# Text encoder before a joint attention block: value tiles by group, up units moved, start and end of the text part rearranged

### What does this kernel compute?

```python
h = tok_emb[input_ids] + pos_emb[position_ids][None]
ext_mask = (1.0 - attention_mask)[:, None, None, :] * finfo.min
scale = 1.0 / sqrt(16)
for i in range(5):
    q, k, v = split(h @ c_attn_w[i] + c_attn_b[i], 3)      # per head
    w = einsum('bhqd,bhkd->bhqk', q, k) * scale
    w = w * causal + -10000.0 * (1.0 - causal) + ext_mask
    a = einsum('bhqk,bhkd->bhqd', softmax(w), v)
    n = layernorm(h + a @ c_proj_w[i] + c_proj_b[i], ln1_w[i], ln1_b[i])
    m = gelu(n @ c_fc_w[i] + c_fc_b[i]) @ mlp_proj_w[i] + mlp_proj_b[i]
    h = layernorm(n + m, ln2_w[i], ln2_b[i])
# then: joint = concat(image, h); joint += rel_attention(norm(joint)); joint += ffn(norm(joint))
```

### Which lines change?

- Values: five tiles of up to 128 rows a group (table `VALUE_AT`) in place of eight of 77. VectorE writes a tile into `v_out` (three buffers), and DMAs on the SyncE queue copy its rows to the items' places in `v_tok`.
- Up units of items 2, 3, 6 and 7 stand right behind the weighted sums on TensorE; the others keep their place.
- VectorE scales the weighted sums (`attend`) ahead of the keys' copies, and the second norm of item 6 ahead of the last keys. The factor of the scores goes from the keys into the causal mask's constant.
- Start: position rows and token rows are gathered and added tile by tile, and the second layer's weights are loaded after the gathers.
- End of the text: the preparation of the relative-position weights moves into the last text items (`PREP_AT`), the last three embedding tiles are interleaved with the position scores of joint item 0, and the joint loop starts at -1. Position buffers of the joint part are doubled (`pos_out[n % 2]`).

```diff
+VALUE_AT = {0: (0, 2), 2: (0, 3), 3: (0, 4), 6: (1, 0), 7: (1, 1)}
+UP_FIRST = (2, 3, 6, 7)
-            (1, 1): (12, 13), (1, 2): (14, 15), (1, 3): (16, 17), (1, 4): (18, 19, 20)}
+            (1, 1): (12, 13), (1, 2): (14, 15), (1, 3): (16, 17)}
-PREP_TURNS = {1: 3, 3: 4}
+PREP_AT = {(1, 0): (0, 1), (1, 1): (2, 3), (1, 2): (4, 5)}
+EMBED_LAST = 18
...
-        steps = range(-3, B)
+        steps = range(-1, B)
...
+            def move_value(n):                                   # SyncE
+                s, i = n // G, n % G
+                need(sp, pv_ps, 0, n - RING + 1)
+                for j, p0, k, r0 in value_pieces(i):
+                    need(sp, v_sb, s, j + 1)
+                    sp.dma_start(v_tok[r0:r0 + k, n % RING, :, :].rearrange("p h e -> p (h e)"),
+                                 v_out[p0:p0 + k, (NTL * s + j) % 3, :, :].rearrange("p h e -> p (h e)")).then_inc(v_in[n % RING].sem, 16)
...
             def weighted(n):                                     # TensorE
-                pe.wait_ge(v_sb.sem, min(n + 3, G * STEPS))
+                value_moved(pe, n)
+                pe.wait_ge(v_sb.sem, valued_by[(n + 3) // G, (n + 3) % G])
...
-            def value(s, i):
+            def value(s, j, n):
+                m, l = tile_rows(j), s // GROUPS
+                cols, out = slice(128 * j, 128 * j + m), bank[4][0:m, 0:D]
...
+                need(pe, aT_sb, 0, min(n - 2, G * STEPS))
+                need(pe, v_sb, s, j)
+                mm(out, hT[:, s % 2, 0, cols], wa[:, l % 2, A_V:A_V + D], start=True, stop=False)
+                mm(out, hT[:, s % 2, 1, cols], wa[:, l % 2, A_V + D:A_V + 2 * D], start=False, stop=True).then_inc(v_ps.sem, 1)
...
                     if 0 <= n - 3 < G * STEPS:
                         weighted(n - 3)
+                    if i in UP_FIRST and is_group(t - 1):
+                        up(t - 1, UP_AT[i])
                     if i in PROJECT_AT and is_group(t + PROJECT_AT[i][0]):
                         project(t + PROJECT_AT[i][0], PROJECT_AT[i][1])
...
-                    if is_group(t):
-                        value(t, i)
+                    if i in VALUE_AT and is_group(t + VALUE_AT[i][0]):
+                        value(t + VALUE_AT[i][0], VALUE_AT[i][1], n)
...
-                    if i in UP_AT and is_group(t - 1):
+                    if i in UP_AT and i not in UP_FIRST and is_group(t - 1):
                         up(t - 1, UP_AT[i])
...
                     if is_group(t):                              # VectorE
                         mask_scores(t, i)
+                    if 0 <= n - 3 < G * STEPS:
+                        attend(n - 3)
                     if i == 1 and is_group(t):
                         keys(t, 1)
                     if i == 5 and is_group(t + 1):
                         keys(t + 1, 0)
-                    if 0 <= n - 3 < G * STEPS:
-                        attend(n - 3)
```

More of the change, by code:

```diff
@@ L226, in early_fusion @@
         last_ps, q_last_sb, k_last_sb = sig("last_ps", 2), sig("q_last_sb", 4), sig("k_last_sb", 4)
-        v_ps, v_sb = sig("v_ps", G), sig("v_sb", G)
+        v_ps, v_sb = sig("v_ps", NTL), sig("v_sb", NTL)
+        v_in = [sig(f"v_in{r}", 16) for r in range(RING)]
         s_ps, masked, biased, maxed, expd = (sig("s_ps", G), sig("masked", G), sig("biased", G), sig("maxed", G),
@@ L265, in early_fusion, with embedded @@
                         transposed[which, t + lag, j] = len(transposed)
+        valued_by, count = {}, 0
+        for t in range(-1, STEPS + 2):
+            for i in range(G):
+                valued_by[t, i] = count
+                count += i in VALUE_AT and is_group(t + VALUE_AT[i][0])
+        def embedded(s, j):
+            return j + 1 if s == 0 else NTL + s
         def turn_bank(which, j):
@@ L271, in tile_rows, with embed_bank @@
             return min(128, GT - 128 * j)
+        def embed_bank(e):
+            return e % 2 if e < 16 else 6 - e % 2
         def embed_rows(e):
@@ L289, in early_fusion, with value_pieces, items_of, value_moved @@
         text_pieces = [sum(len(pieces(g * GT + 128 * j, tile_rows(j), TXT, IMG)) for j in range(NTL)) for g in range(GROUPS)]
+        def value_pieces(i):
+            out, at_ = [], i * TXT
+            while at_ < (i + 1) * TXT:
+                k = min(128 - at_ % 128, (i + 1) * TXT - at_)
+                out.append((at_ // 128, at_ % 128, k, at_ - i * TXT))
+                at_ += k
+            return out
+        v_pieces = [[0] for r in range(RING)]
+        for n in range(G * STEPS):
+            v_pieces[n % RING].append(v_pieces[n % RING][-1] + len(value_pieces(n % G)))
+        def items_of(k):
+            first, j = G * (k // NTL), k % NTL
+            return range(first + 128 * j // TXT, first + (128 * j + tile_rows(j) - 1) // TXT + 1)
+        def value_moved(engine, n):
+            engine.wait_ge(v_in[n % RING].sem, 16 * v_pieces[n % RING][n // RING + 1])
         def text_over(engine):
@@ L403, in positions_of @@
             if unit < 4:
-                dst = pos_out[:, 3 * unit:3 * unit + 2, :]
+                dst = pos_out[n % 2][:, 3 * unit:3 * unit + 2, :]
             else:
                 first = 2 if unit == 4 else 5
-                dst = pos_out[:, first:first + 7:6, :]
+                dst = pos_out[n % 2][:, first:first + 7:6, :]
             return dst, bank[unit % 4][:, 0:2 * WIN].rearrange("p (h w) -> p h w", h=2)
@@ L450, in _ @@
             load_layer(0)
+            for j in range(NTL):
+                sp.wait_ge(emb_in[j].sem, 48)
             load_layer(1)
@@ L523, in write_positions @@
                     sp.dma_start(bass.AP(pos_scratch.tensor, base + 32 * c * MAIN_ROW - 32 * c, [[MAIN_ROW, 32], [1, NH * WIN]]),
[L524 removed]
+                                 pos_out[p][rows, :, :].rearrange("p h w -> p (h w)")).then_inc(pos_written[p].sem, 16)
             def left_base(n):
@@ L542, in write_left @@
                                      ).then_inc(left_written[q % 2].sem, 16)
+            def move_value(n):
[5 more added lines that the diff above has]
+                                 v_out[p0:p0 + k, (NTL * s + j) % 3, :, :].rearrange("p h e -> p (h e)")).then_inc(v_in[n % RING].sem, 16)
+            for t in range(-1, STEPS):
+                for i in range(G):
+                    if 0 <= G * t + i + 1 < G * STEPS:
+                        move_value(G * t + i + 1)
+                    for l in range(2, LAYERS):
+                        if (t, i) == (GROUPS * (l - 1) + 1, 5):
+                            need(sp, h_ok, GROUPS * (l - 1) - 1, NTL)
+                            load_layer(l)
+                    if i == 5 and t >= STEPS - 2:
+                        for j in range(NTL):
+                            store_text(t - STEPS + 2, j)
+            for j in range(NTL):
+                store_text(GROUPS - 2, j)
+            need(sp, v_ps, STEPS - 1, NTL)
+            sp.dma_start(prep[:, 0:P_W], w_prep).then_inc(prep_in.sem, 16)
+            for t in range(2):
+                for i in range(G):
+                    for e in EMBED_AT.get((t, i), ()):
+                        load_patches(e + PAT)
+                        if e >= 3:
+                            store_image(e - 3)
+                    if (t, i) in TILES_IN_AT:
+                        need(sp, s_ps, STEPS - 1, G)
+                        sp.wait_ge(h_stored[0].sem, 16 * text_pieces[0])
+                        for r in range(3):
+                            sp.wait_ge(e_out[r].sem, 16 * e_pieces[r][1])
+                    for k in TILES_IN_AT.get((t, i), ()):
+                        load_tile(k)
+                    if i in DOWN_AT and STEPS + t + DOWN_AT[i][0] == STEPS - 1:
+                        store_text(GROUPS - 1, DOWN_AT[i][1])
+            for e in range(EMBED_LAST - 3, EMBED_LAST):
+                store_image(e)
+            write_positions(0)
+            write_left(0)
+            for e in range(EMBED_LAST, ETL):
+                store_image(e)
             def read_positions(n):
@@ L559, in store_result @@
                 sp.dma_start(out_rows[first:first + rows_of(k), :], yj[0:rows_of(k), k % 3, :]).then_inc(y_out[k % 3].sem, 16)
+            need(sp, h_ok, STEPS - 1, NTL)
+            need(sp, gelu_ok, STEPS - 1, 12)
+            read_positions(0)
+            for r in range(3):
+                sp.wait_ge(e_out[r].sem, 16 * e_pieces[r][2])
+            for k in front_jobs(0):
+                load_tile(k)
             for u in steps:
+                if u == 1:
+                    text_over(sp)
                 for k in front_jobs(u + 2):
@@ L715, in _ @@
                         embed_root(e)
+                    if (t - STEPS, i) == (1, 4):
+                        for e in range(EMBED_LAST, ETL):
+                            embed_root(e)
                     for k in FRONT_SCALE_AT.get((t - STEPS, i), ()):
@@ L719, in _ @@
                         front_root(k)
-            text_over(pool)
```

(230 more changed lines are left out.)

162 lines of the change are left out of this document (65 added, 97 removed).

### Where does the old version spend its time?

The page is one execution under the profiler, slowest core; times in us unless marked ns, Lnnn a source line. Parts: engine busy times, 40 slices in busy tenths (PEclk is TensorE's granted clock), DMA queues, the critical chain, the costliest instruction groups (busy, mean ns, idle before and its releaser), DMA issues. The chain is left out here.

```text
span 1954.8 us, 65819 instructions
## 1 busy us (share of the span) xinstructions
PE 1850.8 (95%) x24910; PEld 1386.4 (71%) x24910; DVE 1501.3 (77%) x3818; ACT 1336.1 (68%) x3002; POOL 1302.3 (67%) x1746
## 2 busy tenths in 40 slices
PE   5899999999999999999999999878899999999988
PEld 3677777777777777777777777754566666666666
DVE  3789988888988898988899888566756666666552
ACT  1377777777777778777777777227677677767762
POOL 4788778778787777877787777543645554554343
PEclk8799999999999999999999999989999999999999
DMA  7000000100001000010000000347655656465520
GB/s 240 10 12 2 2 3 2 55 2 3 2 3 56 2 2 2 2 56 2 2 3 2 9 12 10 101 139 201 181 152 141 165 154 167 128 178 146 146 59 19
DMA packets 99892, 125.63 MB, mean 64 GB/s; under 512 B 7373, under 2 KB 87515, under 8 KB 95185
## 3 DMA queue, kind: packets, MB, share of 16 engines
q1 hardware_dynamic: 98382, 118.96, 22.1%
q0 software_dynamic: 1200, 2.46, 0.4%
HBM read 66.88 MB, written 54.51 MB: 62 GB/s over the span
## 5 line engine op out<-in xcount | busy, mean ns | idle before, releaser
L614 POOL TENSOR_TENSOR sc_all<-sc_all,ext_all 77x924 f32<-77x924 f32 x160 | 316.9, 1981 | 39.2 <-DVE sc_all L1706 37.6
L854 ACT ACTIVATE pT<-bank 77x462 f32<-77x462 f32 x320 | 159.0, 546 | 167.5 <-PE bank L1065 166.8
L911 ACT ACTIVATE ej<-ej,mn 128x159 f32<-128x159 f32 x480 | 198.3, 419 | 47.8 <-DVE mn L1884 47.6
L1706 DVE TENSOR_TENSOR sc_all<-bank,cst 77x924 f32<-77x924 f32 x160 | 178.0, 1113 | 62.0 <-PE bank L1055 61.7
L1143 PE MATMUL bank<-wc,gel 128*128 128x192 f32 (+1 forms) x1200 | 216.8, 331 | 5.4 <-DVE qk_all L1763 3.3
L1143 PEld LDWEIGHTS bank<-wc,gel 128*128 128x128 f32 (+1 forms) x1200 | 196.8, 187 | 14.8 <-issue 10.4
L619 POOL TENSOR_TENSOR sc_all<-sc_all,mx 77x924 f32<-77x924 f32 x80 | 138.6, 1732 | 82.8 <-DVE mx L1711 82.7
L1711 DVE TENSOR_REDUCE mx<-sc_all 77x12 f32<-77x924 f32 x160 | 175.8, 1099 | 0.3 <-POOL sc_all L614 0.2
L1065 PE MATMUL bank<-cst,sc_all 77*77 77x77 f32 x1920 | 162.8, 235 | 9.0 <-DVE sc_all L1706 9.0
L1065 PEld LDWEIGHTS bank<-cst,sc_all 77*77 77x77 f32 x1920 | 158.2, 151 | 17.8 <-issue 11.0
L848 ACT ACTIVATE sc_all<-sc_all 77x924 f32<-77x924 f32 x160 | 156.0, 975 | 1.3
(11 more groups left out here) (187 smaller groups left out, 5065.0 us busy)
## 6 DMA issues: line engine op xcount, KB each, us to landing
pos_scratch<-pos_out SPq DMA_DIRECT2D x128, 285.0 KB, 4.4
pos_in<-pos_scratch SPq DMA_DIRECT2D x32, 954.0 KB, 5.4
pos_scratch<-pos_left SPq DMA_DIRECT2D x64, 142.5 KB, 3.2
pos_in<-pos_scratch SPq DMA_DIRECT2D x32, 238.5 KB, 6.3
row<-in_rows SPq DMA_DIRECT2D x5, 672.0 KB, 5.2
pat<-in_patches SPq DMA_DIRECT2D x21, 153.0 KB
qk_all<-h_in SPq DMA_DIRECT2D x32, 96.0 KB
out<-yj SPq DMA_DIRECT2D x32, 96.0 KB
```

The source lines that it names most:

```text
L614: nc.gpsimd.tensor_tensor(sc[:, k, :, :], sc[:, k, :, :], e.broadcast_to([TXT, NH, TXT]), ALU.add).then_inc(biased.sem, 1)
L854: nc.scalar.activation(pT[:, 6 * half:6 * half + 6, :].rearrange("p h k -> p (h k)"), bank[half][0:TXT, 0:6 * TXT], ACT.Identity).then_inc ...
L911: nc.scalar.activation(e, e, ACT.Exp, bias=mn[:, p, k:k + 1], scale=-1.0, accum_out=dn[:, p, k:k + 1]).then_inc(ex_ok.sem, 1)
L1706: V.tensor_tensor(dst, src, msk, ALU.mult).then_inc(masked.sem, 1)
```

### How long did it take before?

| what | value |
|---|---|
| median of 3 runs | 1953.61 us |
| profiled execution: own time, span | 1956.59 us, 1954.8 us |
| TensorE matmul busy | 1850.8 us (95%), x24910 |
| VectorE busy | 1501.3 us (77%) |
| ScalarE busy | 1336.1 us (68%) |
| GpSimd busy | 1302.3 us (67%) |
| granted TensorE clock, mean | 0.981 |

### What happened to the run time?

Run time went up by 9.4%.

The kernel after takes 2137.61 us (median of 4 runs, 2131.17 to 2145.31) against 1955.14 us of the kernel before: a ratio of 1.0936, 95% interval 1.0909 to 1.0964. That is 182 us slower, where 58 us less were forecast. The profiled execution has a span of 2143.5 us, 188.7 us over the one before.

What follows compares the result with a forecast made beforehand. The prediction took TensorE, 97% busy in the text part, to set the time. It summed 37 + 15 + 6 + 9 - 9 = 58 us saved, so 1896 us, between 1866 and 1924, with chance 0.92 of faster.

Steps and rivals of the forecast that it cites:

- 15 us of its wait: Text part, TensorE: of the value matmul's 18.1 us wait for VectorE's scaled sums, some 15 us was expected to go.
- Value tiles, 37 us: Text part, TensorE: 160 items' value matmuls, 107.4 us, become 100 tiles, about 70 us, removing 37 us.
- matmuls taken out count almost fully: Text part: TensorE, busy 1144.3 of 1180 us, sets the time, so removed matmuls shorten it almost fully.
- New waits, 9 us for a VectorE short of room: Text loop: VectorE, at 1035.7 of 1180 us, less 21, has little room when shortened; 9 us given back.
- Start, 6 us: Kernel start, TensorE short of work from 20 to 40 us: embeddings by tile should return about 6 us.
- End of the text, 9 us: Text's tail, TensorE short of work: first item's position scores and preparation drawn in should return about 9 us.
- Copies of the values hidden in the loop: Values' copies by DMA have about four items of time before their use and should stay hidden.
- The strongest way to the other side: Value copies some 3 us late in each of 20 groups, beyond matmul savings: about 1965 us; chance of slower 0.05.

### Why was the prediction wrong?

The main cause of the loss is the place of four up units on TensorE. Moving them alone, in the kernel before, took 2136.88 us against 1956.84; putting them back alone, in the changed kernel, took 1964.21 against 2137.61. Either way it is 173 to 180 us, of a loss of 182 us.

The step that failed: the prediction counted the moved up units as free filling; its sum has no cost for them. It said that "in items 2, 3, 6 and 7 an up unit and often a projection now stand ahead" of the value matmul and let 15 us of its wait go. That wait did go, from 18.1 to 0.2 us (with the up units moved alone 12.5 us of it stayed, with the value tiles and no moved up units 8.3). But an up unit needs the two PSUM banks that the gelu of the unit before it still reads. ScalarE comes to that gelu only after copies of transposed weights, a table load of 1.28 us, exp (0.97 us) and another table load of 1.28 us; and the copies need TensorE's transposes of the item before. With the up unit ahead of the transposes, each engine waits for the other in turn: TensorE waited 98.2 us for gelu in 57 waits of up to 3.1 us. Taking the two table loads out of ScalarE's chain, at the changed order, with the identity in place of the gelu, removed that wait but for 0.2 us, and 104 us of time. The other 69 us that the order costs stay open: the later transposes or the later projection may make them, which no run separates.

What the waits cost beyond themselves was not foreseen either. With the moved up units TensorE's busy time in the text loop was 1159.5 us, without them 1103.9 us, for the same matmuls: 56 us, at a mean granted clock of 0.96 against 0.99. With 122 us of idle time (193.4 against 71.6 us) that makes the 177 us by which the text loop differs between the two.

The other terms:

- Value tiles, 37 us: the size was right, by some luck. With the up units back TensorE's busy time over the whole run is 1812.2 us against 1850.8 before, 38.6 us less. The sum took the mean of one record as the time of one matmul, but each value matmul stands in the trace as two records that overlap (276 for 138 items). The time did not follow (with the up units put back 1964.21 us against 1956.84 before), because 97% busy was read as "matmuls taken out count almost fully". The eight value matmuls had also covered waits. Items 1, 4 and 5 lost theirs, and TensorE then waits 31.8 us for the transposed rows that ScalarE copies and 15.0 us for VectorE's last keys, where it had waited 0 and 3.3 us. Moving two tiles into items 1 and 4 brought these down to 18.1 and 2.6 us, and the kernel to 1948.32 us, 0.5% below the kernel before.
- New waits, 9 us for a VectorE short of room: the size was wrong, and the largest wait was for another engine. VectorE was 74% busy in the text part of the changed kernel (879.1 of 1180 us). Its last keys did hold TensorE for 25.1 us, where it had been 3.3; but 86.8 us were waits for ScalarE, the least busy of the four compute engines in the text part before (856.4 of 1180 us).
- Start, 6 us: the first scores began 8.6 us earlier (29.8 against 38.4 us), but the first weighted sums at 57.6 against 55.8 us. TensorE stood idle for 8.8 us just before them, and VectorE for 13.0 us before the fourth value tile, for a copy of values:

```profile
57.16 0.36 DVE L1912 TENSOR_TENSOR v_out<-bank,row 128x192 f32<-128x192 f32 x1 [13.00 <-DMA pv_all<-v_out]
57.62 0.74 PE L1171 MATMUL bank<-pv_all 77*32 77x77 f32 x16 [8.78 <-issue]
```

  The fourth tile waits for a free one of the three buffers, and the first weighted sums wait for that tile, which ended at 57.52 us. So the copies of the values held both. They are issued from 45.84 us on, on the queue that had the second layer's weights and the image patches ahead of them; that these made the copies late is argued, not shown.
- End of the text, 9 us: the stretch from the last weighted sum to the first joint score shrank from 89.0 to 86.6 us, and the rest grew from 640.8 to 646.4 us. The two together grew by 3.2 us, so nothing was gained.
- Copies of the values hidden in the loop: right, but for the start. Behind it no value tile of VectorE waits for a copy, and the one named wait of the weighted sums, 0.6 us, is for ScalarE's transposed weights. The strongest way to the other side was named as these copies, and it was not they that made the loss. The 1965 us given for it do not come out of its own terms either: 3 us in each of 20 groups are 60 us, which on 1896 us make 1956, and with the 37 us of the matmuls lost as well 1993.

### What carries over to other kernels?

Before an instruction is moved up to fill a wait, follow back what its own operands and its output buffer wait for, on every engine with an order of its own, until the chain ends or comes back to the engine itself. If it comes back through an instruction that now stands behind the moved one, the move closes a ring whose length is paid each turn; an instruction that ends such a chain belongs behind the one that starts it. And a matmul that goes away also takes its cover with it: ask of each item that loses one which latency stood behind it.

### What did the runs show of the hardware?

A wait of 2.76 us for gelu cost TensorE more than its length. In the windows of the kernel after, around that wait (columns as above):

```profile
700.00:706.00 6.00, 5.85 (x94) 5.03 (x96) 3.62 (x9) 2.83 (x5) 1.37 (x2) 1.00 0.45 177
706.00:709.00 3.00, 0.39 (x24) 0.20 (x12) 2.34 (x4) 2.97 (x5) 2.77 (x4) 1.00 0.15 45
709.00:711.00 2.00, 1.85 (x4) 0.85 (x4) 0.00 (x0) 0.01 (x1) 1.92 (x3) 0.65 0.00 0
711.00:713.00 2.00, 2.00 (x7) 1.15 (x7) 0.00 (x0) 0.00 (x0) 0.70 (x1) 0.50 0.00 0
713.00:715.00 2.00, 2.00 (x23) 1.99 (x22) 1.27 (x4) 0.96 (x3) 0.32 (x1) 1.00 0.00 0
```

After three microseconds almost without matmuls (0.39 us busy) the granted clock falls to 0.50, the lower of its two levels, 1.2 GHz, for most of 709 to 713 us, and is back at 1.00 from 713 us. The first four matmul records of that up unit took 1.95 us, where the same four took 1.27 us after a wait of 1.28 us. The Trainium skill, page "TensorE: Matmul & The Clock Gate", section "What's actually happening", says that the clock is set by how busy the engine has been recently; this trace agrees, with 1.00 before the wait and 0.50 after it.

A table load took 1283 ns in the mean here, 115 of them ahead of the primer. The Trainium skill, page "ScalarE: Activation LUTs", section "What ACT_TABLE_LOAD costs", gives about 1283 ns for the load and about 1380 ns more for a drain at each switch. The trace agrees with the first. It shows no second, so the measurement decides here: exp ends at 681.17 us, the load runs from 681.19 to 682.47, and the primer starts at 682.49 us.
